# Gram products one sample at a time, in a recommendation tower on one core

## What was changed

Each sample gets a matmul of its own, with 32 weight columns and 28 moving columns, written to the 32 partitions of its side; there are no unwanted blocks. The Gram of a tile is one step with one set of copies (two halves in the last tile) instead of four batches, so that a tile has 16 copies of four times the width instead of 64. XT has the four samples of a quad innermost, so that the slots of one sample lie four elements apart, and all writers of XT write runs of four.

```diff
-BATCH = 32
-BATCHES = [(t, s) for t in range(TILES) for s in range(0, P, BATCH)]
 SIDE = P // 4
-QUADS = BATCH // 4
+QUADS = SIDE // 2
 
...
-    return [(0, SIDE - QUADS), (SIDE - QUADS, SIDE)] if t == LAST else [(0, SIDE)]
+    return [(0, QUADS), (QUADS, SIDE)] if t == LAST else [(0, SIDE)]
...
 SCHEDULE = [
-    "gram0 weights1 next0 next_out0 gram1 next1 next2 next_out1 weights2 next_out2 gram2 "
-    "next3 next_out3 next4 next_out4 weights3 gram3 parts0",
-    "gram0 next0 next_out0 split gram1 make0 prev_one prev_relu next1 next_out1 prev_bias "
-    "gram2 next2 next_out2 prev_hidden make1 gram3 lookup next3 next_out3 prev_two parts0 "
+    "gram0 weights1 next0 next_out0 next1 next2 next_out1 weights2 next_out2 "
+    "next3 next_out3 next4 next_out4 weights3 parts0",
+    "gram0 next0 next_out0 split make0 prev_one prev_relu next1 next_out1 prev_bias "
+    "next2 next_out2 prev_hidden make1 lookup next3 next_out3 prev_two parts0 "
     "next4 next_out4",
-    "gram0 next0 next_out0 prev_bias prev_one prev_relu gram1 gram2 prev_hidden next1 gram3 "
+    "gram0 next0 next_out0 prev_bias prev_one prev_relu prev_hidden next1 "
     "next_out1 parts0 prev_two next2 next_out2",
-    "rows3 prev_one rows4 rows_out3 rows_out4 prev_relu gram0 prev_hidden gram1 gram2 parts0 gram3 "
+    "rows3 prev_one rows4 rows_out3 rows_out4 prev_relu prev_hidden gram0 gram1 parts0 "
     "parts1 prev_bias prev_two one0 one1 hidden0 bias hidden1 two",
 ]
...
-        XT = sb("XT", [P, TILES, P, SLOTS])
+        XT = sb("XT", [P, TILES, SIDE, SLOTS, 4])
...
-        ps1 += [gram[:, 2 + half, 0:H1 // 2] for half in range(2)]
+        ps1 += [gram[:, half, 0:H1 // 2] for half in range(2)]
...
-                return XT[:, :, :, SLOT_DENSE], src.rearrange("d (t p) -> d t p", t=TILES)
+                return XT[:, :, :, SLOT_DENSE, :], src.rearrange("d (t q i) -> d t q i", t=TILES, i=4)
             _, t, g = bank
             k = len(group(t, g))
             s = SLOTS_GATHERED[GROUPS[g][0]]
-            return (XT[:, t, :, s:s + k].rearrange("d p s -> d s p"),
-                    src[:, 0:k * P].rearrange("d (s p) -> d s p", s=k))
+            return XT[:, t, :, s:s + k, :], src[:, 0:k * P].rearrange("d (s q i) -> d q s i", s=k, i=4)
...
-        def gram_bank(batch):
-
-            return 4 if batch == len(BATCHES) - 2 else 0 if batch == len(BATCHES) - 1 else 2 * (batch % 2)
-
-        def pair_block(batch, i, j):
-
-
-            t, s0 = BATCHES[batch]
-            bank, n = gram_bank(batch), rows_of(j)
-            src = psum[32 * i:32 * i + n, bank:bank + 2, :].rearrange("p b (q c) -> p (b q) c", q=4)
-            src = src[:, :, COLS * i:COLS * (i + 1)].rearrange("p q (m x) -> p x m q", x=4)[:, j, :, :]
-            dst = Z[32 * j:32 * j + n, t % 2, :, :].rearrange("p m (i q) -> p i m q", i=4)
-            return dst[:, i, :, s0 // 4:s0 // 4 + QUADS], src
+            return [(XT[:, :, :, s, :], bank_to_XT(bank)[1]) for s in REPEATS.get(slot, [])]
+
+        def gram_bank(t):
+
+            return 2 * (t % 2)
+
+        def pairs_done(t, x):
+
+            return PAIR_COPIES * (PARTS_UP_TO[t] + x + 1)
+
+        def pair_block(t, x, i, j):
+
+
+            q0, q1 = part_pieces(t)[x]
+            bank, n, halves = gram_bank(t) + q0 // QUADS, rows_of(j), (q1 - q0) // QUADS
+            src = psum[32 * i:32 * i + n, bank:bank + halves, 0:QUADS * COLS]
+            src = src.rearrange("p b (q m x) -> p x m b q", m=SOURCES, x=4)[:, j, :, :, :]
+            dst = Z[32 * j:32 * j + n, t % 2, :, SIDE * i + q0:SIDE * i + q1]
+            return dst.rearrange("p m (b q) -> p m b q", b=halves), src
...
                 elif step == "gram":
-                    batch, = a
-                    t, s0 = BATCHES[batch]
-                    bank = gram_bank(batch)
+                    t, x = a
+                    q0, q1 = part_pieces(t)[x]
+                    bank = gram_bank(t)
 
                     for b in (("onehot", n_onehot - (t < PARTLY_FROM)), ("rows", t, len(GROUPS) - 2), ("rows", t, len(GROUPS) - 1)):
                         pe.wait_ge(*copied_out(b))
-                    if bank == 4:
-
-                        n = banks.index(("hidden", LAST))
-                        pe.wait_ge(*copied_out(banks[n - 2]))
-                        pe.wait_ge(*copied_out(banks[n - 1]))
-                    elif batch == len(BATCHES) - 1:
-
-                        pe.wait_ge(pairs_act, PAIR_COPIES * (batch - 2))
-                        pe.wait_ge(pairs_dve, PAIR_COPIES * (batch - 2))
-                    elif batch >= 2:
-                        pe.wait_ge(pairs_act, PAIR_COPIES * (batch - 1))
-                        pe.wait_ge(pairs_dve, PAIR_COPIES * (batch - 1))
-                    for q in range(QUADS):
-                        quad = XT[:, t, s0 + 4 * q:s0 + 4 * q + 4, :]
-                        last = nc.tensor.matmul(psum[:, bank + q // 4, q % 4 * P:q % 4 * P + 4 * COLS],
-                                                quad, quad[:, :, 0:COLS], start=True, stop=True)
+                    if t >= 2:
+                        pe.wait_ge(pairs_act, pairs_done(t - 2, 0))
+                        pe.wait_ge(pairs_dve, pairs_done(t - 2, 0))
+                    for q in range(q0, q1):
+                        for i in range(4):
+                            sample, at = XT[:, t, q, :, i], q % QUADS * COLS
+                            last = nc.tensor.matmul(psum[32 * i:32 * i + 32, bank + q // QUADS, at:at + COLS],
+                                                    sample, sample[:, 0:COLS], start=True, stop=True)
                     last.then_inc(gram_ready, 1)
...
```

More of the change, by code:

```diff
@@ L157, in order @@
             steps += {
-                "gram": [("gram", 4 * t + x), ("pairs", 4 * t + x)],
+                "gram": [("gram", t, x), ("pairs", t, x)],
                 "parts": [("parts", t, x)],
@@ L313, in bank_to_XT @@
                 src = featT[:, banks.index(bank) % 2, 0:(TILES - PARTLY_FROM) * P]
-                return (XT[:, PARTLY_FROM:TILES, :, SLOTS_GATHERED[-1]], src.rearrange("d (t p) -> d t p", p=P))
+                return (XT[:, PARTLY_FROM:TILES, :, SLOTS_GATHERED[-1], :],
+                        src.rearrange("d (t q i) -> d t q i", q=SIDE, i=4))
             if bank[0] == "onehot":
                 src = gram[:, bank[1] % 4, :]
-                return XT[:, :, :, SLOTS_ONEHOT[bank[1]]], src.rearrange("d (t p) -> d t p", t=TILES)
+                return XT[:, :, :, SLOTS_ONEHOT[bank[1]], :], src.rearrange("d (t q i) -> d t q i", t=TILES, i=4)
             src = featT[:, banks.index(bank) % 2, :]
             if bank[0] == "dense":
-                return XT[:, :, :, SLOT_DENSE], src.rearrange("d (t p) -> d t p", t=TILES)
+                return XT[:, :, :, SLOT_DENSE, :], src.rearrange("d (t q i) -> d t q i", t=TILES, i=4)
             _, t, g = bank
@@ L331, in repeats_of @@
                 slot = SLOTS_ONEHOT[bank[1]]
-            return [(XT[:, :, :, s], bank_to_XT(bank)[1]) for s in REPEATS.get(slot, [])]
-        def gram_bank(batch):
-            return 4 if batch == len(BATCHES) - 2 else 0 if batch == len(BATCHES) - 1 else 2 * (batch % 2)
-        def pair_block(batch, i, j):
-            t, s0 = BATCHES[batch]
-            bank, n = gram_bank(batch), rows_of(j)
-            src = psum[32 * i:32 * i + n, bank:bank + 2, :].rearrange("p b (q c) -> p (b q) c", q=4)
-            src = src[:, :, COLS * i:COLS * (i + 1)].rearrange("p q (m x) -> p x m q", x=4)[:, j, :, :]
-            dst = Z[32 * j:32 * j + n, t % 2, :, :].rearrange("p m (i q) -> p i m q", i=4)
-            return dst[:, i, :, s0 // 4:s0 // 4 + QUADS], src
+            return [(XT[:, :, :, s, :], bank_to_XT(bank)[1]) for s in REPEATS.get(slot, [])]
[10 more added lines that the diff above has]
+            return dst.rearrange("p m (b q) -> p m b q", b=halves), src
         def by_side(tile):
@@ L466, in _ @@
                     if a[0] == "dense":
-                        copy(denseT[0][:, :, :, :], by_side(src)).then_inc(dense_hi, 1)
+                        copy(denseT[0][:, :, :, :], src.rearrange("d t q i -> d t i q")).then_inc(dense_hi, 1)
                     for repeat in repeats_of(tuple(a)):
@@ L477, in _ @@
                 elif step == "pairs":
-                    batch, = a
-                    t = BATCHES[batch][0]
+                    t, x = a
                     if t < 2:
@@ L485, in _ @@
                         act.wait_ge(Zlo_ready, PARTS_UP_TO[t - 1])
-                    act.wait_ge(gram_ready, batch + 1)
+                    act.wait_ge(gram_ready, PARTS_UP_TO[t] + x + 1)
                     for i in I_ACT:
                         for j in range(4):
-                            copy(*pair_block(batch, i, j)).then_inc(pairs_act, 1)
+                            copy(*pair_block(t, x, i, j)).then_inc(pairs_act, 1)
                 elif step == "relu":
@@ L553, in _ @@
                         dve.wait_ge(Zlo_ready, PARTS_UP_TO[t - 1])
```

(13 more changed lines are left out.)

## The program it belongs to

```python
e = jnp.stack([tbl_0[ids[:, 0]], tbl_1[ids[:, 1]], ..., tbl_25[ids[:, 25]]], axis=1)   # [512, 26, 128]
combined = jnp.concatenate([dense[:, None, :], e], axis=1)                             # [512, 27, 128]
interactions = jnp.einsum('bfd,bgd->bfg', combined, combined)[:, TRIU_I, TRIU_J]       # 351 pairs
h = jnp.concatenate([dense, interactions, dense], axis=1)                              # [512, 607]
h = jnp.maximum(h @ W_top1 + b_top1, 0.0)                                              # [512, 512]
h = jnp.maximum(h @ W_top2 + b_top2, 0.0)                                              # [512, 256]
y = h @ W_top3                                                                         # [512, 1]
```

## Where the time went without the edit

| What | Value |
|---|---|
| Median of 3 runs | 130.34 us (130.14 to 131.72) |
| The profiled execution's own time | 131.73 us |
| Its span | 129.9 us |
| TensorE matmuls, weight loads | 105.5 us, 88.4 us |
| VectorE, ScalarE, GpSimd | 78.9 us, 88.4 us, 78.5 us |

### Profiler output for the unedited kernel

One profiled execution on the slowest core, in us unless ns is written; L12 is line 12 of the kernel. 1 busy time (PEld: TensorE's weight loads), 2 busy tenths in 40 slices (PEclk: granted clock), 3 DMA queues, 4 the chain that ended last, 5 costly groups with the idle time before them and its releaser, 6 DMA issues. The chain is left out here.

```text
span 129.9 us, 2056 instructions
## 1 busy us (share of the span) xinstructions
PE 105.5 (81%) x618; PEld 88.4 (68%) x618; DVE 78.9 (61%) x232; ACT 88.4 (68%) x210; POOL 78.5 (60%) x78
## 2 busy tenths in 40 slices
PE   6929983959989896877689999728999898896691
PEld 6917862738668576777577899515899668885670
DVE  5189529768969660757489995670047831878502
ACT  3057599999999973999989599553058944973130
POOL 1778877887878887877778878777778600000000
PEclk9996899999999999999999999997799999999999
DMA  1799999969899612211212112112212100000000
GB/s 52 228 254 311 268 357 259 262 172 228 247 268 334 150 39 49 61 49 52 58 43 66 40 40 59 42 43 64 52 51 62 42 20 0 0 5 0 0 0 1
DMA packets 6716, 14.06 MB, mean 108 GB/s; under 512 B 2217, under 2 KB 2986, under 8 KB 6706
## 3 DMA queue, kind: packets, MB, share of 16 engines
q1 hardware_dynamic: 4338, 9.08, 25.7%
q0 software_dynamic: 2368, 4.85, 13.9%
HBM read 13.93 MB, written 0.00 MB: 107 GB/s over the span
## 5 line engine op out<-in xcount | busy, mean ns | idle before, releaser
L418 POOL DMA_INDIRECT rows<-tbl,index x74 | 78.3, 1058 | 24.6 <-issue 21.9
L557 DVE COPY Z<-psum 32x56 f32<-32x56 f32 (+1 forms) x128 | 27.7, 216 | 21.9 <-PE psum L685 18.1
L426 ACT ACTIVATE XT<-psum 128x512 f32<-128x512 f32 (+2 forms) x34 | 32.6, 1060 | 4.6 <-PE psum L661 3.6
L685 PE MATMUL psum<-XT 128*128 128x112 f32 x256 | 31.2, 276 | 5.1 <-ACT XT L426 4.0
L426 ACT ACTIVATE Z<-psum 32x56 f32<-32x56 f32 (+1 forms) x128 | 26.4, 206 | 12.9 <-PE psum L685 10.1
L685 PEld LDWEIGHTS psum<-XT 128*128 128x128 f32 x256 | 29.7, 192 | 6.8 <-ACT XT L426 5.0
L527 DVE TENSOR_SCALAR onehot_dve<-onehot_ids,row_id 125x512 fp32r<-125x512 int32 (+1 forms) x60 | 23.7, 463 | 3.3 <-DMA onehot_ids<-ids_by_table 3.2
L643 PE MATMUL psum<-onehot_dve,table_hi 125*128 125x512 f32 (+1 forms) x60 | 19.3, 394 | 6.0 <-ACT table_hi L426 5.9
L643 PE MATMUL psum<-onehot_dve,table_lo 125*128 125x512 f32 (+1 forms) x60 | 20.0, 410 | 1.4 <-DVE table_lo L502 1.3
L643 PEld LDWEIGHTS psum<-onehot_dve,table_hi 125*128 125x128 f32 x60 | 10.7, 190 | 9.0 <-ACT table_hi L426 6.7
L661 PE MATMUL psum<-ident,rows 128*128 128x128 f32 x74 | 11.7, 276 | 5.8 <-DMA rows<-tbl,index 3.0
(11 more groups left out here) (43 smaller groups left out, 83.4 us busy)
## 6 DMA issues: line engine op xcount, KB each, us to landing
tables_raw<-tbl SPq DMA_DIRECT2D x4, 560.0 KB
onehot_ids<-ids_by_table SPq DMA_DIRECT2D x8, 256.0 KB, 6.7
tables_raw<-tbl SPq DMA_DIRECT2D x4, 448.0 KB
rows<-tbl,index POOLq DMA_INDIRECT x74, 2.6
w_raw<-w_pairs SPq DMA_DIRECT2D x1, 768.0 KB, 7.1
w1d<-w_dense SPq DMA_DIRECT2D x1, 512.0 KB, 6.1
w2s<-w SPq DMA_DIRECT2D x1, 512.0 KB
tables_raw<-tbl SPq DMA_DIRECT2D x4, 65.0 KB
```

The lines of the kernel that those rows point to most:

```text
L418: pool.indirect_dma_start(rows[:, t % 2, k, :], None, tables[f], bass.IndirectOffsetOnAxis(ap=index[:, t, f:f + 1], axis=0),).then_inc(gat ...
L426: return nc.scalar.activation(dst, src, ACT.Copy)
L557: nc.vector.tensor_copy(*pair_block(batch, i, j)).then_inc(pairs_dve, 1)
L685: last = nc.tensor.matmul(psum[:, bank + q // 4, q % 4 * P:q % 4 * P + 4 * COLS], quad, quad[:, :, 0:COLS], start=True, stop=True)
```

## Timing with the edit

Slower: a run takes 3.9% more time than it did.

The changed kernel takes 136.2 us (134.95 to 137.02, 4 runs) against 131.03 us before: a ratio of 1.0386, 95% interval 1.0245 to 1.0528, so it is slower. The traces are of one execution each, 137.02 us for the changed kernel (the slowest of its four) and 131.73 us for the kernel before, and so lie above the medians by about as much.

The account below looks back on a forecast made before the run. The gathers, issued one after another until 102.41 us, and the tail behind them set the end. Gram from 107.2, copies and parts ending at 118.6 against 121.4, save some 2.6 of 130.34 us: 127.6 us, range 123.0 to 139.0.

Parts of the forecast that it names:

- ScalarE sheds some 15 us on copies to XT, mostly off the path: ScalarE's copies to XT over the whole kernel: runs of four elements save some 15 us, mostly off the path.
- The Gram of tile 3 starts at 107.2 us: Tail behind the gathers: tile 3's Gram starts at 107.2 us, against 107.81 before; its halves end at 111.0 and 114.8.
- 29 ns a record, 7.4 us for tile 3's Gram: TensorE in the tail: if cost follows width, a narrow record takes 29 ns and a half tile 3.7 us.
- Copies of 0.3 us, 2.4 us for eight: VectorE's Gram copies in the tail: 112 columns instead of 56, about 0.3 us each, 2.4 us for a half tile's eight.
- Parts take 1.3 us behind the last copies: VectorE in the tail: after the second Gram half, copies of 2.4 us and parts of 1.3 us end at 118.6 us.
- The last 8.5 us stay: End of the kernel, behind tile 3's last parts: the last 8.5 us stay as they are.
- The rival: narrow records at 55 ns, 141 us: Gram on TensorE: fixed cost or stride makes records 55 ns, Gram 30 to 56 us; chance of over 2% slower 0.33.

## Looking back

### Why the prediction was wrong

**The main cause of the slowdown is XT's new layout: it makes the gathers late, and TensorE waits for them and then works at half clock.** The layout alone, put into the kernel before, gave a ratio of 1.0254 (134.59 us); the changed kernel with the old layout back gave 0.9959 (131.39 us), against 1.0386 for the whole change. Together the layout and the rest cost more (some 5 us) than the two apart (3.0 and -0.3 us). The gathers go with the layout: in the five traced kernels with the new layout the last one is issued at 103.73 to 105.19 us, in the three with the old one at 101.22 to 102.41, with no overlap, on average 2.5 us apart (one trace for each kernel). Of the 5.1 us between the traces before and after, the last gather's delay is 2.78. Layer one of tile 2, at half clock behind a wait for gathered rows, adds 1.9 (4.8 us instead of 2.9).

How a gather is held up is seen in the timeline. Of the changed kernel, 24 to 34 us, VectorE's subtractions that split a table, and the gathers issued beside them:

```profile
26.24 1.23 DVE L503 TENSOR_TENSOR table_lo<-tables_raw,table_hi 125x1024 fp32r<-125x1024 f32 x1 [1.60 <-ACT table_hi L428]
26.33 2.06 POOL L420 DMA_INDIRECT rows<-tbl,index  x1 [0.30 <-issue]
...
31.24 1.49 DVE L503 TENSOR_TENSOR table_lo<-tables_raw,table_hi 125x1280 fp32r<-125x1280 f32 x1 [0.99 <-ACT table_hi L428]
31.52 2.13 POOL L420 DMA_INDIRECT rows<-tbl,index  x1 [0.31 <-issue]
```

The same two subtractions in the kernel before:

```profile
27.26 1.22 DVE L502 TENSOR_TENSOR table_lo<-tables_raw,table_hi 125x1024 fp32r<-125x1024 f32 x1 [1.96 <-ACT table_hi L426]
27.82 1.58 POOL L418 DMA_INDIRECT rows<-tbl,index  x1 [0.30 <-issue]
...
31.61 1.49 DVE L502 TENSOR_TENSOR table_lo<-tables_raw,table_hi 125x1280 fp32r<-125x1280 f32 x1 [0.35 <-ACT table_hi L426]
32.54 1.48 POOL L418 DMA_INDIRECT rows<-tbl,index  x1 [0.30 <-issue]
```

An undisturbed gather takes 0.94 us. Each of these four ends 0.92 us after VectorE's subtraction has ended (26.33 + 2.06 = 28.39, and 26.24 + 1.23 = 27.47), so it waited for it, longer the earlier in the subtraction it was issued. The Trainium skill, GPSIMD Engine Reference, section 1 (Specifications), says that GpSimd's SBUF interfaces are shared with VectorE and contended by its instructions with two SBUF inputs; these rows agree. Quicker copies to XT let ScalarE reach the table splits at other moments, and the gathers then meet VectorE's work differently: 81.0 us of gathers instead of 78.3, 2.7 of the 2.78 us that the last one comes late. Nearly all of what the gathers took over 0.94 us each lies in those that were issued while VectorE was at work. In sum it was 8.4 us before and 11.1 after. The eight subtractions account for 3.9 and 5.6 of this, so for 1.7 of the 2.7; most of the rest comes from the gathers beside the subtraction that splits the pairs' part of the first layer's weights (0.1 and 0.9). With the layout alone it was not the subtractions (4.0) but the comparisons that make the one-hot rows (4.4 instead of 3.6) and the weights' split (0.6). So with which work the gathers collide differs from kernel to kernel. That they lose more with the new layout holds in all five traces (9.7 to 11.1 us, against 7.6 to 8.4 with the old one); why it must be so was not tested.

Point by point:

- *ScalarE sheds some 15 us on copies to XT, mostly off the path.* The size was right: 597 ns instead of 1118, 13.9 us. "Off the path" was the step that failed. The work was off the path, but it set the moments of VectorE's work on the tables, and the gathers, which are on the path, run into that. The prediction took the gathers' end, 102.41 us, as given; the last gather was issued at 105.19.
- *The Gram of tile 3 starts at 107.2 us.* It started at 112.86. Of the 5.05 us against before (107.81), 2.78 are the late gathers. Most of the rest is half clock: TensorE waited 4.31 us for rows, the granted clock was 0.5 behind that wait, and layer one of tile 2, which stands in front of the last rows, took 4.8 us instead of 2.9. With TensorE kept busy by idle matmuls in that wait the layer took 2.9 us and the kernel 132.9 us, though 1.35 us of that gain lie in gathers that came earlier by themselves.
- *29 ns a record, 7.4 us for tile 3's Gram.* The sum was nearly right (7.8 us), the reason wrong. A record takes 16 to 18 ns (110 in 1.96 us), but TensorE stands still 1.3 to 1.7 us after each run of about 128: two standstills, 3.0 us. The runs are those of the instruction blocks: the queue fetched 11 packets with 0.18 MB, 16 KB each, against 5 before. The two that belong to these standstills landed at 114.72 and 118.68 us, and the records went on 1.4 us behind each, at 116.14 and 120.07. With half the records left out the Gram took 3.5 us with one standstill; with records that read neighbouring elements, 110 in 1.14 us, it took 7.7. The Trainium skill, Runtime: NRT & Kernel Launch, section Instruction fetch mechanics, gives blocks of 16 KiB, which agrees, and calls the cost of crossing one mostly hidden, which these rows contradict.
- *Copies of 0.3 us, 2.4 us for eight.* Right: 274 ns and 2.41 us.
- *Parts take 1.3 us behind the last copies.* Mis-sized: the schedule has both halves of the Gram ahead of both parts, so two of them stand there, 2.6 us (123.14 to 125.72). Gram, copies and parts, which were to take 11.4 us (107.2 to 118.6), took 12.86, against 13.58 before. (From 121.4 to 118.6 the forecast saved 2.8 us, and not the 2.6 that it named.)
- *The last 8.5 us stay.* They became 9.3: the first 1.6 us of them ran at half clock.
- *The rival: narrow records at 55 ns, 141 us.* No record took that (18 ns). The stride of four elements does cost (1.96 us against 1.14 for 110 records), but it hides behind the instruction supply: without it the ratio was 1.0335.

With the old layout the rest of the change breaks even (0.9959): in that trace Gram, copies and parts of tile 3 took 9.6 us instead of 13.6, and the end behind them, the first 3.6 us of it at about half clock, 10.0 instead of 8.5. So half clock behind the narrow matmuls is not the layout's doing. One block boundary of tile 3's Gram TensorE passed there without a standstill, while the changed kernel stood at it for 1.31 us: with the old layout that block was fetched at 102.97 us, ahead of the Gram, in the changed kernel at 113.55, 0.7 us into it. Why the fetch came at another point of the work is left open.

### What to carry to other kernels

Where GpSimd issues gathers one behind another, its stream is a path of its own, and a change elsewhere that only shifts VectorE's long operations on SBUF can lengthen it (here by 2.7 us over 74 gathers); compare the time of the last gather and the total gather time before looking at the tail. When a matmul is cut into many small ones, count instructions as well as columns: here a run of 110 to 127 records was used up in 1.1 to 2.3 us, and where they ran one behind another, the next began some 3.9 us after the last one had. An engine made faster ahead of a fixed stream only waits longer, and here TensorE's wait of 4.31 us was followed by a granted clock of 0.5; with idle matmuls in the wait it was 1.0.

### What the runs showed of the hardware

- A write of ScalarE to SBUF in runs of four fp32 elements took 597 ns for 128 x 512, as into a plain tile (595); one element at a time, 128 bytes apart, 1115 to 1118 ns.
- Narrow fp32 matmuls (32 weight columns, 28 moving, four column groups in turn) took about 10 ns each from neighbouring elements and 18 ns with a stride of four elements (110 records in 1.14 and in 1.96 us).
- TensorE stood still 1.0 to 2.2 us at instruction blocks of 16 KB, and in the changed kernel each of the six such standstills ended 1.4 to 1.6 us after a block had landed. With records of half the duration the standstill grew by what the records saved (1.14 + 2.15 = 3.29 us, against 1.96 + 1.31 = 3.27).
- A gather's issue on GpSimd, 0.94 us alone, ended 0.92 us after the end of a VectorE subtraction of two SBUF operands that was running when it was issued, in the four cases shown. Over all eight traces it was 0.81 to 0.96 us; a gather issued within 0.03 us of the subtraction's start was not held up.
